# 24 TensorE steps on constants and a memset in two later halves, in a kernel of routed experts and attention

### Which function is being tuned?

```python
def ffn(tokens):                                # 8 experts, the best 2 of each token
    probs = softmax(tokens @ router_w.T + router_b)
    w, idx = top_k(probs, 2);  w = w / (sum(w) + 1e-10)
    y_all = einsum('nh,ehd->ned', tokens, expert_weights)
    return weighted sum of the two chosen experts

def attention(x):                               # 8 heads of 128, 2 kv heads, latent width 32
    q = x @ wq
    k = (x @ wk_down) @ wk_up;  v = (x @ wv_down) @ wv_up
    p = softmax(causal(q @ k.T / sqrt(128)))
    return (p @ v) @ wo

x = x + 0.5 * ffn(layernorm(x))
x = x + attention(layernorm(x))
x = x + 0.5 * ffn(layernorm(x))
```

### Which lines change?

24 steps "d" are added to TensorE's order. Each takes a PSUM bank of its own choice in the order (it waits until the bank's last user is done, as any step does) and makes two matmuls of the bf16 identity on itself, 512 columns each, into it; nothing reads the result, and the bank's next user waits for nothing on its account. The memset of the key stack's constant rows leaves the setup and becomes two steps "b" of VectorE's order, one for each of the stack's two buffers, each just for the batches that use it; the first scores of batches 0 and 1 wait for them. The orders of all five engines are laid out anew; the tail of TensorE's order has three of the 24 steps, the others stand from the start to a little after the first scores.

```diff
+N_SPARE = 24
+SPARE = 2
 PE_ORDER = steps(
-    "uX6uL7PPY2PY3Y6Y5Y7Y2UY3Y6PX5UL7Y2Y0Y1Y6Y3x5Y7Y0Q2K5Y1Q6W2X3M7M5M1M0M6M3L7M5M1M0M6x3M5M1K0M6R5M1Q6M0X5M1M0SM"
-    "6M5M1SSLSM0M6SM5SSM1M0SM6SM5M1V0R6M5M1SM5M6VVSM1M5SM6SVM1SSM5M6SM1SSM0SM5M6M1V0M5M7Y6M1Y5Q7Y1SM6Y5M1Y7Y6M1VR"
...
+    "d6d6d6uX6ud7PL7PY2d3PY3Y6Y5X7PY2Y3Y6L7Y5d2Y2UUY3Y6d5Y5d1x1d0Y0Y7Q2d3K3Y1Y6d5Q5d2W2d7M7M0d3M3M1M6M5M7d0d0M0x3"
+    "M1M6d5X5M7M2Q0M1R3M6K7X5d2L0M1M6LQ5M7d1M1SSM6Sd7M7W1SM6d5SM5SM1SM7M6M5SM1M7V6R5SM1M7VM5M1M7SVM5M1SSM7VSM5Y1S"
...
 DVE_ORDER = (
-    "XXXXNNwwwwwXwwwIHGGGXGGXGGXGGGGGGXGGGGNGGXGGNXGGXPCCCCXPXCCPCCPCxCCCPCXPXCCCIXxhNxGGxGnnGGGGGGGGGGNGGGGGGGGG"
-    "GPCXCCChjCCXPCChCQCCCKxCCCCXxXxQIxnnMMMMMMMMMjMMMMKRMMQIMMMMGMMGMMGMMGGMMGMGMXRGXGMGGGXGXMGNMGMGMGMMDMGMGMGN"
...
+    "XXXXNNwwXwwXXwwXwwINNHGGGGGGGGGGGGGGGGGGGGGGGXCPCCCCCCXICXCPPCCCGGCGCCCxGGxxGGPPGGxXnnXXGXGGGPGGPGGPGGhGGGGC"
+    "hPXCCCjCCNCCXCQCCCNKCCCCxXQXxhxXxnnbMMMMMMMMMjMMIMRQMMIKMGMGMGMGMGQMMMGMMMGMGMMGGGGRGMGMGMGMGMGMGGGMMGDGMMMC"
+    "CCMCCCDMMCCMMxMMMMCMCBDCCRxMMCCMCCMMxDMxCnnMMMMMCCMCbMMjMMCCMCCMMKMQMCMDCMCCDxMCCMCCMxMxBQMxRXnnMMMMMMMMMMjM"
...
+    "d": [("spare", i) for i in range(N_SPARE)],
...
-            V.memset(k_stack[MROW:KROWS, :, :, :], -MUNIT).then_inc(set_up, 1)
...
+                elif step == "b":
+                    V.memset(k_stack[MROW:KROWS, next(unit_rows), :, :], -MUNIT).then_inc(units_set, 1)
...
-                if use is None:
+                if use is None or use[0] == "spare":
                     return
...
+            def spare(i):
+                into = take(("spare", i))
+                for _ in range(SPARE):
+                    mm(into[:], ident_b[:], ident_b[:].unsqueeze(1).to_broadcast([P, CH // P, P]), start=True, stop=True)
...
             def scores(n):
                 b, q, held = score(n)
                 c, g = QUADS[q]
+                if n % NS == 0 and b < 2:
+                    pe.wait_ge(units_set, b + 1)
```

More of the change, by code:

```diff
@@ L202 @@
 PE_ORDER = steps(
-    "uX6uL7PPY2PY3Y6Y5Y7Y2UY3Y6PX5UL7Y2Y0Y1Y6Y3x5Y7Y0Q2K5Y1Q6W2X3M7M5M1M0M6M3L7M5M1M0M6x3M5M1K0M6R5M1Q6M0X5M1M0SM"
-    "6M5M1SSLSM0M6SM5SSM1M0SM6SM5M1V0R6M5M1SM5M6VVSM1M5SM6SVM1SSM5M6SM1SSM0SM5M6M1V0M5M7Y6M1Y5Q7Y1SM6Y5M1Y7Y6M1VR"
-    "7Y5Y1M6M7VVM5SSY6M1SM7SM5M0SM1SY7SM5W0SY1M6M0M7SM5SY6M0SSY7M5SM0M6M1Sx5VM0SM6Y1M5M0SSQ6M5M7SM0SVSK5M7SSY6M0Y"
-    "1Q7SVVR5SM6M0M1M7M5M6SSVM0M1M7SSV5SM6M0SM1SVSM7SM6M0M1SM7SVx6M0SM1VSR7X5SM0Q6M1SX7SM0K1SY5SL0LVSR7SJ1JW6SSVV"
-    "SM7M6SVM7M0SSM6JM7M5SSM0M6JSM7M5M0SM1SM6V7VSM5SM0M1M6SVM5SSM0Y1SM6Q7SM5Y0SY6M1SM7SY5SY1M0SSM6M7V0VR6SSY5Y7SM"
@@ new lines @@
+    "M1M6d5X5M7M2Q0M1R3M6K7X5d2L0M1M6LQ5M7d1M1SSM6Sd7M7W1SM6d5SM5SM1SM7M6M5SM1M7V6R5SM1M7VM5M1M7SVM5M1SSM7VSM5Y1S"
+    "SM7M6Y0M5SY7Y6M1SM5M0V7M1Y5M6M0SM1Y6M0SSM1VM0R1Y5VM6Y1M0M5M6VM0SY1SM5SY6M7SSM0M5SM7SY0M5SM7VSx1SSM5M6SY7M5SK"
+    "1SM6W5SM0M6SM5Q7SY0SM6M1Y5SSY7M6Y1Q0SM6M5VM6SVM7M5SM1SVR6M7M0SM5M6VV1M7M0M5M6SVSx7M0SM5SM6M0SW7SK5SQ6SM0M7VS"
+    "M5M0M6SM7J1R5SJJJSM0SVM6SSM7M1M0M5SM6SVM7SM1M0M5M6SSX7X1SM0VL5LM7SM1SM6VSR0SM7Q1M6SM7SVM6SSV7M1SSM6Y0SM1M6SV"
+    "SM1SM6VM1SY6M5SY7SY1M5SY0M7Y6SM5SJ7JJJR5SSM1V7VSM5Y0SM6SM1Y5SM6M1SVVSY5M0SY6M1SM7SV5M0SSM1M6M7VM0M1SM6x7Y0M1"
@@ new lines @@
+    "SVM6Y1SM7K6Q0W1VSM7SM6Y1M0M7SY5SM6Y0SSQ7M6Y1z5SVM6SM0z7SR6SVVl1lSM5M0M7SM6SVSM5M0M7J6JJSM5SJx0SM7SM6VSW5M0SQ"
+    "7SM6K5SM0M6SV0VSM7SM5M6Y1SQ7M5SM6VM5SY7R1M6Y5M0SSY1Y6Y5M0M7SSM1VVM0M7SX6SY1M0SX5SM7M0SY6M7L1LVSM5Y0SM6Y7SSM5"
+    "VVM6SSM5Y0Y7R6SY5Y6SSM0V7VM0SY5SM0SY6SVM1SM0SY6M7M1M5SSY0Y7Y1SSM6Y5SM0M6V7SSM0J6JJJR1SM0Y5SSY6Y0VVVM5M1SSY6M"
+    "0M5SSY1M7M0SV5VM7SSM0M1x6Y7M0SY1SM0SVVSM6M0M1SQ5Q6K0M1SM7Y5Y1M0SSM7VM0SSM5M7Y1SY0M6SM5VSM7SM6W1SM0SVR5SM7M6S"
+    "M1M0M5M7SVVM6SSM1x0M5M7SSM6M1SQ5SM0M7SK6SM1R5SV0VVSM7SM6Q1SM5SM7VSSM6M0VSM5SM7M6M0SM1SVSM5SM7M6M0SVSSM1M5M7S"
@@ L217 @@
+    "M6M0SM1M5SVSSW7M6M0M1M5SSM6J7JR0SM1SM5V6VVSM1M0SM5M6SJJSSM1M0V5SM7SM6M1M0SR7SVVSSVSSJ6JSM1M7SM5M0SM1SJJM7SSM"
+    "5V0M1SM7M5SVSSVVSM1M6Sz7M5M0SSM1VSM6M5SM0M1SM7z6SM5SVSVSR0Sl1lSY7SY5SY6SVSSVSV0VSSY1Y7SSY5Y6SSVSY1SY5SY7SY1S"
+    "J6Jz0Y5SSJJVVSY7Sz0SY5SY6SY1SVSSl0lVSSVV5VVY2Y7Y3Y6Y1Y5J0JJJY2Y7z3Y6Y1Y5l0Y2Y7Y3Y6d1Y1Y5Y2z7Y3Y6l1Y0Y7Y5Y2d3"
+    "Y3d6Y6Y0Y7Y5Y2Y1Y3"
 )
 DVE_ORDER = (
-    "XXXXNNwwwwwXwwwIHGGGXGGXGGXGGGGGGXGGGGNGGXGGNXGGXPCCCCXPXCCPCCPCxCCCPCPXPCCCIXxhNxGGxGnnGGGGGGGGGGNGGGGGGGGG"
@@ new lines @@
+    "hPXCCCjCCNCCXCQCCCNKCCCCxXQXxhxXxnnbMMMMMMMMMjMMIMRQMMIKMGMGMGMGMGQMMMGMMMGMGMMGGGGRGMGMGMGMGMGMGGGMMGDGMMMC"
+    "CCMCCCDMMCCMMxMMMMCMCBDCCRxMMCCMCCMMxDMxCnnMMMMMCCMCbMMjMMCCMCCMMKMQMCMDCMCCDxMCCMCCMxMxBQMxRXnnMMMMMMMMMMjM"
+    "XMMXXXXKMNNQMDMMMMDJMRDMMMMMMMMMMIIMMMGXGMMGMGGGMGMQGMGGGzGRGMGMGGMMGGGGMGMGGDMDMCDCCCCMMzMXBCXCCzXzCJzzRzXz"
+    "mCxmCCXMMMMCxCCCMNMDNxxnCnCMCDMCMMMMMMMMMjMCCxCCMKDQMDMMMMCCCDCDMCQBCxMCCxiMixnRnGGMMGMGMGMGGMGMGJMGGjMMGGGG"
+    "MGMGGGMGGQGKMGMzMMMQMMDCCRMMCDCCCCCMMzCCMMCCMMIMIMCGCGCCMGGGMzMGCMGGCCCMGMRGCCGCGGCGMGGCCCGMGCDGGGCGGCMCCDMM"
@@ L229 @@
+    "MMCDCMCCMDMCCMBxCCMJzMCCzCCRzCCxzzCmmCxMMxnDMnDCCMMDMCCMMMxMCCjCMCDMMMQMKMCMMCCCMQMMCCMxCCMMxMBxnnMRMMMMMMMM"
+    "MjMMMQMDMKDMRMMDMDMDMMQMMMMMMMMMMMMMMMMMMMMMMRMDMMMJMzBMMzMMMDDRDMMDzMMDMMMzMMJzzMzzMDmMMMMmMiMMMMMMBiGRGGGG"
+    "GGDGGGGGGGGGGGGGGGGCCCCCCCCDCACCCACCCCDACACDCCiCDCCCJzzAAzzAmCmiACCGGCGGGGGGGGGGCGCGCGCGGGGGGDGDGDCCCCCCCCCC"
+    "CCJCCCCzzzzimmCCGCGCGCGGCGGCGCGGGGGCGGCCGCGGCGGGCGCCGiCCCGCGCGGGCGCGCGGGGGCGCGCGCGGCGCGGGCGCGCCCCCCCCCCCCCCC"
+    "C"
 )
 ACT_ORDER = (
-    "NNNNXHPLPCPCPCCNCNCCNCNCCCCPCCXCCPLPnnnnPCCCxCCCCNCQCCCKCNCCNNCCQXnnnnxNNKWRNNQXEEEEEEEELREEEEEEEEEOECCCECQC"
@@ L232 @@
[L232 to L236, removed]
@@ L237 @@
-    "CECCECCEECCzEECCCEEElECCCCCCCmmmCCOmCCCzCCCCCCCCCClCmCmmmCCCCzCCCCCCCCCCClCCCCCCCCCCCCCCCCCCCCCCCCC"
+    "NNNNXHPNPNLPPNNCCCCCCXCCCCCCCCCCLPPPnnnnCCCCxCCCCQCCCKCCCCCPQnnnNnNNNWxNXNNNQRKXEQEEWELEEEEREEEEEEOCCECCCCCE"
+    "CCCCEEEECRCCCCEOCEECECEEnCEEnnnCECExEECECEWEKEQEECCECCCCQECCEEEERnnEnnEExEEEEKWEQEEEOENRNNEENEENEENNENEXXEEE"
+    "EEERQEELEEEEEEEECCECOCECCCCEEEERCECECCECEECECCEEOECCCmCmEEEEnnnnmxECCmmCCEKEWQmmEECOECECmCCCECQECzEERzEEEEEE"
+    "nnnnEENlxEENEWEQEKENEEECCCQNNCEEERCCCCEEONECCNCCENEXEECCXCCEEEECLECECCEECRCCECEECCCCEEECCCEECECOECECCEECCCCE"
@@ L238 @@
+    "ECCCCEERECCCECOEECECCEEnCnnnEExCCEEECEEQCQKEOCCCECEEECCECECEEEmWEREmEEnnnnEExEEEQEEERKmEEEOEEmQEEEEEEEEEEEEE"
+    "EEEWEEmmEEREEEOEEEEERmEEEEEEEEEmOEEEEEEEEOzEEEEEEzEEEERElEmEEmEmECCCCEmCEECCCEECCECECCECECCECCCECEOzCmCmmEmC"
+    "EECECEECEzEECEECElCCCCOCCCmCmCCCCCCCCmmCCCCzCCCCCCClCmmCCmCCmCCCCzCCCCCClCCCCCCCCCCCCCCCCCCCCCCCCCC"
 )
 POOL_ORDER = (
-    "NNNNNNNNNNNNNNFFFFFFFFFFFFNnnnnnnnNNNNNNFFFFFFFFFFFFnnnnnnnZZZZZZZZNZZZZZNZNNZNNZZFFFZNYFZFFFZFFFFFnnnnnnnAF"
-    "AFAFAFAFZFAFYFZZZFZZFZFZFAnnnnnZnZnAAAAAAZZZNZZAZZAZZAZZNZNNZZZZZZFZYNFZFNZFFFZFYFFZZFFFnnnnZZnZnZZZnYAAmFmF"
@@ L242 @@
-    "mmmAFNmFmFFAAZFZFZFAFFZFZZnYZnnnZnZZnnAAAAAAFFFAFFZAFZZFFFYZFFFZFZFFZZZZAZFZZAZFFZFFZFZFFZFZFFFZYZFZFFZFFFZZ"
-    "mmZFZmFmFmmnnZnnnmnnZAZFYFAFAFAFAZFFZAZZZZFZZFFFZAZFAnnYnnnnnAAAAZZAZZZZZZZAZAAYZZZZZZZZZYZZZZZZZZZYAmmZmZmA"
-    "AAmZmZZZAmZZZAZZAZAYFFFFFFFFFFFFFFFFZZFZZFFFFZZZZYZFFZmmmmFmmmFFFFFYFFFFFFFmmmmmmmFFFFFFFFFFFFFFFFFFFFFFFFFF"
+    "NNNNNNNNNNNNNNFFFFFFFFFFFFnnnnnnnFNFFFFFNFFFFFFNnNnnnnnNnNNZZZZZZZZZZZZZZFFFZZFFZZFZYFZFFFFFnnnnnnnAAFAFAZFF"
+    "FZFAFZFFZFZZFFZZnnnnnnnAAZZANYNNNNNNAAAAZAZZZZZAZZAZYZZAZZZZZZYFZFFZZZFZFmFmFZNZmmmNZmFZFFFNFmnZnnnZNNnnFZnF"
@@ L245 @@
+    "FZNANAFYFFAAFFFZFFFZnnZnnnYZnnZZAZAZZAZAAAAAFFFFFFAAFFZZFZFFZAZFFZZZFFZZZFFAZFZFYZFFZFZFZFZFZYFFZFZFZZFZZFZF"
+    "mFmFFZmFmmnmnnnZnnZnYFFFZAAmAFAFFFAFZFFFFZZnZnZZnnnnnZZAZAZAAYAAAZZZAZZAZZZAZZZZAZYZZZZZZZZZZZZZYZZYZAZAAAmA"
+    "mZZmZmZmmZZZmZAAFZFZFAFFFFFFYFFFFFFFZZZZmZFZYmmZZmFZFZFFmFFmFmYFFFFFFFFFFmFmmmmFmFmFFFFFFFFFFFFFFFFFFFFFFFFF"
     "FFFFFFFFFF"
@@ L247 @@
 SP_ORDER = (
-    "LQQQKKKQQLQRRKKQQKQRRQQQRRLQQQKKKRQQRLQRKKQQQRKRRQQQRRQKKQQKQRRQQKKQQQKRRRROQQQRRQQQKKOKRRQQQQQQKKKRRQRRQQRR"
+    "LQQQKKKQQQRQRKKQQKQRRQQRRKLQKKQQLQQQRRKQQKQKRRLQRQRQRRQKQKKQRQRQQQKQKQKRRQRQQRRROQQQKKQKQQRROKQQRQKKRQQRRQRR"
     "RROOOOOO"
@@ L259 @@
     "M": [("block", m) for m in range(NB * NM)], "R": [("row", Q) for Q in range(NB * NQ)],
-    "V": [("den", Q) for Q in range(NB * NQ)],
+    "V": [("den", Q) for Q in range(NB * NQ)], "d": [("spare", i) for i in range(N_SPARE)],
 }
@@ L397, in macaron @@
         set_up = sem("set_up")
+        units_set = sem("units_set")
         prep_pe = sem("prep_pe")
@@ L715, in prepare_small @@
                 copy(upT[:], bank[0][:, 0:2 * DL]).then_inc(prep_act, 1)
-                act.wait_ge(set_up, NE + 4)
+                act.wait_ge(set_up, NE + 3)
                 copy(rwT[:, 0:NE], bank[0][:, 2 * DL:2 * DL + NE]).then_inc(prep_act, 1)
@@ L992, in step @@
                                 dve.wait_ge(rb_loaded, N_DMA)
-                                dve.wait_ge(set_up, NE + 3)
+                                dve.wait_ge(set_up, NE + 2)
                                 dve.wait_ge(weight_step, WEIGHT_STEPS)
@@ L1119, in _ @@
```

(5 more changed lines are left out.)

### What did one profiled run look like?

The page is one execution under the profiler, slowest core; times in us unless marked ns, Lnnn a source line. Parts: engine busy times, 40 slices in busy tenths (PEclk is TensorE's granted clock), DMA queues, the critical chain, the costliest instruction groups (busy, mean ns, idle before and its releaser), DMA issues.

```text
span 455.4 us, 9961 instructions
## 1 busy us (share of the span) xinstructions
PE 402.3 (88%) x3129; PEld 184.5 (41%) x3129; DVE 391.9 (86%) x1220; ACT 330.1 (72%) x752; POOL 356.3 (78%) x563
## 2 busy tenths in 40 slices
PE   1865769999999899999999999998999999989981
PEld 0532323344334444444455444434444543344430
DVE  5799777999988898998989988778778988789894
ACT  3458453669779678698988777967985889877663
POOL 4178111489998768999999877997979499989886
PEclk9999788999999999999999999999999999999996
DMA  6202220020211110011020010031020000000001
GB/s 183 57 24 49 62 54 1 1 60 1 58 55 38 19 33 5 1 37 54 2 54 2 25 35 4 1 75 37 25 44 23 2 2 4 0 24 25 24 24 47
DMA packets 21125, 14.52 MB, mean 32 GB/s; under 512 B 2952, under 2 KB 20944, under 8 KB 21072
## 3 DMA queue, kind: packets, MB, share of 16 engines
q1 hardware_dynamic: 21072, 13.88, 12.7%
HBM read 3.78 MB, written 2.10 MB: 13 GB/s over the span
## 4 chain that ended last, share of the span: by engine, by line
PE 51%; DVE 13%; ACT 9%; POOL 8%; issue 7%; DMA 6%; SPq 5%; ACTq 0%; POOLq 0%; DVEq 0%
PE bank L1337 11%; PE bank L1379 10%; PE bank L1359 9%; PE bank L1384 4%; DVE dve_sum L1048 3%; ACT prob L818 3%; PE bank L1279 3%; ACT scaled L783 3%; PE bank L1281 3%; PE bank L1280 3%; SPq L575 2%; DMA q_stack<-mT_lo 2%; DMA k_stack<-k_lo 2%; POOL sums L517 2%; PE bank L1401 2%
## 5 line engine op out<-in xcount | busy, mean ns | idle before, releaser
L818 ACT ACTIVATE prob<-bank,exp_scale 128x512 f32<-128x512 f32 x288 | 189.8, 691 | 52.8 <-PE bank L1359 45.5
L1337 PE MATMUL bank<-k_stack,q_stack 96*128 96x512 f16 (+3 forms) x384 | 102.7, 337 | 12.5 <-DMA k_stack<-k_lo 6.2
L1359 PE MATMUL bank<-q_stack,k_stack 98*128 98x512 f16 (+3 forms) x384 | 103.8, 331 | 7.9 <-ACT prob L818 3.8
L783 ACT ACTIVATE scaled<-bank,gate 128x128 f32<-128x128 f32 x256 | 81.6, 378 | 26.2 <-POOL x L673 10.3
L517 POOL TENSOR_TENSOR sums<-sums,prob 128x1024 f32<-128x1024 f32 x42 | 98.8, 2360 | 0.8 <-ACT prob L818 0.8
L1068 DVE TENSOR_REDUCE m_part<-bank 128x1 f32<-128x512 f32 x128 | 83.6, 678 | 12.3 <-PE bank L1337 12.0
L690 POOL TENSOR_SCALAR_AFFINE_SELECT prob<-prob 128x256 f32<-128x256 f32 (+1 forms) x160 | 56.7, 367 | 34.0 <-ACT prob L818 33.7
L1064 DVE CUSTOM_DVE_ANT_0 masked<-bank,mask_qk 128x384 f32<-128x384 f32 (+1 forms) x128 | 75.5, 613 | 8.7 <-PE bank L1337 8.5
L1379 PE MATMUL bank<-prob,v_lat 128*32 128x512 f32 (+3 forms) x768 | 79.5, 498 | 0.0
L1359 PEld LDWEIGHTS bank<-q_stack,k_stack 98*128 98x128 f16 x384 | 34.9, 98 | 63.9 <-ACT prob L818 31.2
L666 POOL TENSOR_TENSOR pair_sum<-dve_sum,scaled 128x256 f32<-128x256 f32 x64 | 50.1, 782 | 12.4 <-DVE dve_sum L1048 8.7
(11 more groups left out here) (164 smaller groups left out, 613.8 us busy)
## 6 DMA issues: line engine op xcount, KB each, us to landing
q_stack<-q_hi SPq DMA_DIRECT2D x32, 128.0 KB, 3.1
x<-in_L_attn_x SPq DMA_DIRECT2D x8, 256.0 KB, 3.7
q_stack<-q_lo SPq DMA_DIRECT2D x16, 128.0 KB, 3.3
out_x<-x SPq DMA_DIRECT2D x8, 256.0 KB, 2.3
k_stack<-k_hi SPq DMA_DIRECT2D x16, 64.0 KB, 2.8
we<-in_L_ffn_expert_weights SPq DMA_DIRECT2D x1, 512.0 KB, 4.2
x<-in_L_attn_wq SPq DMA_DIRECT2D x1, 512.0 KB, 6.1
x<-in_L_attn_wo SPq DMA_DIRECT2D x1, 512.0 KB, 7.3
```

What stands on the lines that cost most here:

```text
L783: nc.scalar.activation(scaled[:, tile % NTB, i, :], home_of(("y", f, n, 2 * t))[:, i * D:(i + 1) * D], ACT.Copy, scale=gate_of(f, n, t)[:, ...
L818: nc.scalar.activation(prob[:, n % NP, :], bank[ST + n % NST][:], ACT.Exp, scale=exp_scale[:, 0:1]).then_inc(p_ready, 1)
L1337: last = mm(into[:, n * w:(n + 1) * w], q_stack[0:MROW, c, g * NR + r, (i % TC) * P:(i % TC + 1) * P], k_stack[0:MROW, b % 2, g, k:k + w], ...
L1359: last = mm(into[:, at:at + CH - off], k_stack[:, b % 2, g, j * P:(j + 1) * P], q_stack[:, c, g * NR + r, off:CH], start=at == 0, stop=Tru ...
```

### How fast was the old version?

| | |
|---|---|
| time, median of 2 runs | 458.37 us (458.22 to 458.52) |
| profiled execution, its own time | 457.17 us |
| its span in the trace | 455.4 us |
| mean granted TensorE clock | 0.977 |
| busy, share of the span | PE 88%, PEld 41%, DVE 86%, ACT 72%, POOL 78% |
| chain that ended last | PE 51%, DVE 13%, ACT 9%, POOL 8%, issue 7%, DMA 6%, SP's queue 5% |

### What did the forecast say?

The prediction took a serial chain in the front to set the pace, with TensorE over nine tenths busy after 80 us. Terms -1.5 - 4.2 + 1 + 1 = -3.7 us, plus 1 us gained from new orders, gave 453.5 us, range 447 to 459.

### Did it help?

New time over old: 0.9678, so faster.

The kernel with the change took 442.68 us (median of 11 runs, 441.89 to 444.0), the kernel before 458.36 us (median of 10, 454.27 to 459.58). The ratio is 0.9678, with a 95% interval of 0.9648 to 0.9708: faster by 3.2%, which is 14.8 us of 458.36 (the medians lie 15.7 us apart). The forecast was 453.5 us with a range from 447 to 459, so it went the right way and was far too small.

A forecast was written before the change was run, and what follows sets the result against it.

The forecast's parts named there:

- the memset: Setup, ahead of the first chunk's statistics on VectorE: moving the memset away starts that chain about 1.5 us sooner.
- the clock: TensorE after its key and query stack waits: new steps leave it less idle before the clock falls, gaining 4.2 us.
- the cost of the new steps: TensorE: 48 matmuls of 512 columns, mostly run in waits, with perhaps 1 us on the chain.
- the orders laid out anew: New orders around the added steps: may bring a little more, put at 1 us.
- The step that failed: First 80 us: the change acts there; TensorE is over nine tenths busy afterwards, so time gained is mostly kept.
- the net: TensorE's stretches at 1.2 GHz: 4.2 us gained from the clock less 1 us for the new steps.
- two stretches after the waits for stacks: TensorE after waits of 2.9 and 3.2 us: 5.4 and 7.3 us of work, up to 2.7 and 3.6 us gained.
- The charge: VectorE's two later memset halves, some 1.7 us each: 1 us charged, as the second stands in a full stretch.

The follow-up runs named there:

- the kernel before with the later stacks: Kernel before plus 30 idle 32-byte loads on SyncE ahead of the stacking transfers of batches 1 to 3; 462.46 us, ratio 1.0108.

### Why was the prediction right in direction and wrong in size?

**The main cause of the 14.8 us was charged at 1 us.** The prediction added up the memset, the clock and the cost of the new steps, took the orders laid out anew for an accompaniment and gave them 1 us. With the new orders alone, without the steps on constants and with the memset in one piece in the setup, the kernel took 448.13 us against 457.25 us: 9.1 us. Two thirds of that lead in matmuls done come behind 80 us. The mechanism there: the old orders put the first use of a stack right where its transfers land, with 6.7 us of TensorE waits between 80 and 400 us (3.2 for keys, 2.7 for maxima rows, 0.8 for queries). The new orders mostly have more steps in between (13 became 30 at the keys of the second batch's first chunk), and these waits are 0.4 us with the new orders alone, and none in the whole change. An intervention bears this out: loads of 32 bytes ahead of each group of stacking transfers, 0.2 to 0.4 us each, made the kernel before 4.6 us slower, its waits for stacks growing by 5.1 us, and the new kernel not slower at all (442.08 us). What else the new orders gain, in the front above all, is not taken apart.

**The step that failed.** The prediction said that the front is where the change acts, as past the first 80 us TensorE is over nine tenths busy in nearly every slice, so that a microsecond gained in front is mostly kept. The digits were read rightly, but it doesn't follow that nothing is to be had there, and so the term of the orders was put at 1 us without a reason from a row. Of the 260 us from 80 to 340 us TensorE was idle for 9.5 in the kernel before and for 2.3 in the kernel after. The rows behind the forecast listed waits up to 82 us only; the same view of the rest shows 6.7 us of waits of the very kind found in front, on the engine that is busy most. An order laid out anew acts on all of them at once.

**The clock: the net was met, and half of its length is no price for it.** It was said that the new steps keep TensorE from 1.2 GHz in two stretches after the waits for stacks, for 4.2 us less 1 us of cost. With the 24 steps taken out of the new kernel the time at 1.2 GHz within the first 80 us rose from some 3.4 to 17.6 us, and the kernel took 445.62 us, about 3 us more. So the net of 3.2 us was met. In the old orders, from which the 4.2 us were worked out, the same remedy brought less: with 12 steps on constants in the two waits alone both stretches were at the full clock, and 13.6 us less of the low clock brought 1.9 us (455.39 us against 457.25), the steps' cost included, where the forecast had 6.3 us as half of the two stretches' work and two thirds of that as the gain. That the net was met in the new orders is thus in part luck. Part of the rest goes into waits: at the full clock TensorE was idle for 0.26 and 0.13 us of two 2 us windows in which it had been busy throughout. Another row says the same: the kernel before with the added loads is the same program up to its first load at 116 us, and its mean clock over the first 80 us was 0.87 against 0.91 in the kernel before, 20.8 against 14.4 us at 1.2 GHz, yet by 80 us both had carried out 340 matmuls. The Trainium skill, "TensorE: Matmul & The Clock Gate", section "Loop structure matters more than you think", says that a long wait for a DMA between matmuls lets the clock drop. The trace agrees: both low stretches of the kernel before came at waits for a stack, of 2.9 and 3.2 us.

**The memset.** 1.5 us were expected from the earlier start and 1 us was charged for the halves, 0.5 us net. The first transposes started 2.0 us sooner, and within the new orders the halves brought 2.5 us (448.13 to 445.62 us, uncertain by about 2). The charge was real elsewhere: the halves put into the old orders made the kernel slower by 2.2 us (459.48 us), where TensorE waited for a reduction behind the second one. In the kernel after, TensorE has no wait for a maximum's reduction between 80 and 400 us, so there was slack at that place.

**The parts and the sum.** Orders 9.1, memset 2.5 and constants about 3 us are 14.6 us. They add up to about the whole because each is the step from one kernel to the next, so the sum proves nothing by itself; the constants' part also compares kernels of two groups of runs, and by the ratios it is 3.5 us. In another sequence they come out otherwise: on the old orders memset and constants (12 steps in two waits) were worth -2.2 and +1.9 us.

**What stays open.** Which letters of the new orders matter was not tried one by one, nor were the old orders run with the first uses of the stacks alone moved back, so the share of the 9.1 us that belongs to the stacks rests on the waits (6.3 us of them gone) and on the added loads. In the first 80 us the new orders alone took 6.6 us of idle time away (28.4 to 21.8 us) while TensorE's busy time over the run grew by 5.1 us (402.3 to 407.4 us); that the low clock falling on denser work explains the latter fits the mean clock of 0.91, but wasn't separated.

### What carries over to other kernels?

Where the bounding engine is 95% busy, list its remaining waits by name over the whole span before judging a new order of work: here 7 us of waits in seven pieces weighed more than the two visible dips of the clock in the front. Put the first use of something staged by DMA well behind the last issue, and test the slack by adding a small transfer in front: a kernel that loses the delay has none. Price a low-clock stretch by a run with and without the steps that prevent it, not by half its length, and put a step of 1 or 2 us on a busy engine only where nobody waits behind it.

### What did the runs show of the hardware?

- Small loads of 32 bytes cost SyncE's queue 0.22 to 0.44 us each, 0.23 us in the median; the stacking transfers cost it some 0.6 us each. In the kernel before the key stacks were used 1.9 to 2.3 us after the end of the last issue where TensorE waited for them. The Trainium skill, "DMA: Bandwidth & Descriptors", section "Anatomy of one DMA — SWDGE (gpsimd) path", gives a fixed cost of about 2.0 us for a DMA of another issue path; the trace of these transfers is near it.
- The clock fell without a wait as long as the 2.9 and 3.2 us of the kernel before. In the new kernel TensorE stood 1.84 us for `down_v_lo` until 42.45 us and 0.56 us for the key stack until 43.96 us, and from 44.4 us on matmuls ran at 1.2 GHz (window 40 to 50 us: 0.83). In the kernel before with the later stacks it fell in the steady part too, after a wait of 1.77 us at 307 us:

```profile
306.00:308.00 2.00, 0.90 (x11) 0.60 (x15) 0.86 (x5) 0.10 (x2) 2.00 (x4) 1.00 0.23 61
308.00:310.00 2.00, 2.00 (x12) 0.44 (x10) 0.95 (x3) 0.91 (x2) 1.39 (x4) 0.54 0.00 0
```

- VectorE's memset of two rows took 3.47 us for 4,096 elements a row and 1.76 us for 2,048: the cost goes by the length of the row.
